# Cross-attention on one core: where in a step the product of queries and key weights stands

### Which function is being tuned?

```python
x = x + xattn(layernorm(x), ctx)      # x: 64 x 64 x 256, ctx: 64 x 256 x 192
x = x + causal_attn(layernorm(x))
x = x + moe_ffn(layernorm(x))         # 8 experts, top 2

def xattn(x, ctx):                    # 16 heads of 64
    q, k, v = x @ Wq, ctx @ Wk, ctx @ Wv
    sim = einsum('bhid,bhjd->bhij', q, k) * 64 ** -0.5
    return softmax(sim) @ v (heads joined) @ Wo + bo
```

### What does the change do?

The early unit goes from behind the scores to behind the values, and the late unit from behind the values to the end of TensorE's step, behind the transposes, the product with the values and the output projection. On ScalarE the copy of a late unit's high part goes from its own step to the head of the next one, and that of an early unit from the head of the step to behind the copy of the values. On VectorE the subtractions of an early unit go behind those of the projection; those of a late unit already stood in the next step, behind the row maximum, and stay there. The first tile keeps its order. No work is added or taken away, and the waits are the same ones.

```diff
--- before.py
+++ after.py
@@ -526,8 +526,6 @@
                             absorb(*late[:3], two_banks=True)
                             if EARLY_WK + p < PAIRS:
                                 turn_wk(EARLY_WK + p)
-                        elif early is not None:
-                            absorb(*early[:3], two_banks=False)
                         if proj is not None:
                             if u == 1 and p == 0:
                                 pe.wait_ge(xt_done, t // 2 + 2)
@@ -542,8 +540,8 @@
                                 pe.wait_ge(s_ctx, 3 * t + 3)
                                 pe.wait_ge(s_rem, t + 1)
                             values(n, u, p)
-                        if late is not None and not first:
-                            absorb(*late[:3], two_banks=False)
+                        if early is not None and not first:
+                            absorb(*early[:3], two_banks=False)
                         if p == PAIRS - 1 and u == 0 and look:
                             turn_x(t // 2 + 1)
                         if (not first if p < LAG_T else cur):
@@ -582,6 +580,8 @@
                                 x for q in range(PAIRS) for x in hi_lo(
                                     ot_hi[:, q, :], ot_lo[:, q, :], wo_hi[:, q * D:(q + 1) * D],
                                     wo_lo[:, q * D:(q + 1) * D])]).then_inc(y_mm, 1)
+                        if late is not None and not first:
+                            absorb(*late[:3], two_banks=False)
 
                 pe.wait_ge(s_const, CONSTS)
                 for _ in range(WARM):
@@ -650,9 +650,11 @@
                         cur, w = not drain, p % 2
                         proj = projection(t, u, p, first, look, drain)
                         early, late = [absorption(t, u, p, first, look, drain, k) for k in (False, True)]
-                        if early is not None:
-                            absorbed_hi(*early, two_banks=first)
+                        behind = unit_behind(t, u, p, first, look, drain)
+                        if behind is not None:
+                            absorbed_hi(*behind, two_banks=False)
                         if first:
+                            absorbed_hi(*early, two_banks=True)
                             absorbed_hi(*late, two_banks=True)
                             if EARLY_WK + p < PAIRS:
                                 wk_hi_copy(EARLY_WK + p)
@@ -676,8 +678,8 @@
                                 keep_values(k, t, k)
                         elif cur:
                             keep_values(n, t, p)
-                        if late is not None and not first:
-                            absorbed_hi(*late, two_banks=False)
+                        if early is not None and not first:
+                            absorbed_hi(*early, two_banks=False)
                         if p == PAIRS - 1 and u == 0 and look:
                             xt_hi_copy(t // 2 + 1)
                         if w == 1 and (not first if p < LAG_PV else cur):
@@ -740,10 +742,10 @@
                             absorbed_lo(*late[:3], two_banks=True)
                             if EARLY_WK + p < PAIRS:
                                 wk_lo_copy(EARLY_WK + p)
-                        elif early is not None:
-                            absorbed_lo(*early[:3], two_banks=False)
                         if proj is not None:
                             q_lo(*proj)
+                        if early is not None and not first:
+                            absorbed_lo(*early[:3], two_banks=False)
                         if first and p == 0:
                             split_wv()
                             rem_lo(0, 0)
```

### Where does the old version spend its time?

The page is one execution under the profiler, slowest core; times in us unless marked ns, Lnnn a source line. Parts: engine busy times, 40 slices in busy tenths (PEclk is TensorE's granted clock), DMA queues, the critical chain, the costliest instruction groups (busy, mean ns, idle before and its releaser), DMA issues. The chain is left out here.

```text
span 2462.8 us, 55962 instructions
## 1 busy us (share of the span) xinstructions
PE 2246.8 (91%) x18992; PEld 2002.1 (81%) x18992; DVE 1602.1 (65%) x3655; ACT 1290.3 (52%) x3906; POOL 842.3 (34%) x1022
## 2 busy tenths in 40 slices
PE   7999999999999999999999699999999984999996
PEld 6888888888888888888888599999999972888885
DVE  6666656665656565656565688898898857545442
ACT  4554555455545454555454466666667640445442
POOL 2332333332323333333323222222222230667664
PEclk8999999999999999999999899999999995999998
DMA  3000000000000000000000400000000011433434
GB/s 109 18 19 13 21 24 18 9 26 17 26 9 26 17 26 9 26 17 26 9 13 6 146 10 10 17 17 9 17 17 9 18 44 37 97 78 77 102 53 103
DMA packets 61946, 82.52 MB, mean 34 GB/s; under 512 B 9936, under 2 KB 45520, under 8 KB 61808
## 3 DMA queue, kind: packets, MB, share of 16 engines
q1 hardware_dynamic: 48912, 63.46, 8.1%
q0 software_dynamic: 12960, 18.12, 4.4%
HBM read 59.80 MB, written 25.96 MB: 35 GB/s over the span
## 5 line engine op out<-in xcount | busy, mean ns | idle before, releaser
L411 POOL TENSOR_TENSOR p_sb<-p_sb,rinv 128x512 f32<-128x512 f32 x256 | 279.0, 1090 | 906.9 <-DVE rinv L760 906.9
L668 ACT ACTIVATE p_sb<-s_ps,nmax 128x256 f32<-128x256 f32 x512 | 238.1, 470 | 282.0 <-DVE nmax L735 278.8
L757 DVE COPY pt_sb<-t_ps 128x512 f32<-128x512 f32 x256 | 176.9, 691 | 191.4 <-PE t_ps L554 190.7
L918 POOL TENSOR_TENSOR sp_sb<-sp_sb,srinv 128x512 f32<-128x512 f32 x128 | 133.1, 1040 | 426.2 <-DVE srinv L1112 426.2
L735 DVE TENSOR_REDUCE nmax<-s_ps 128x2 f32<-128x512 f32 x256 | 176.4, 689 | 156.8 <-PE s_ps L65 155.2
L65 PE MATMUL qk_ps<-q_sb,wkt_hi 128*128 128x256 f32 x496 | 142.4, 309 | 102.8 <-DVE qk_hi L57 95.2
L65 PEld LDWEIGHTS qk_ps<-q_sb,wkt_hi 128*128 128x128 f32 x496 | 93.6, 189 | 165.8 <-DVE qk_hi L57 135.6
L1060 ACT ACTIVATE sp_sb<-sm_sb,snmax 128x128 f32<-128x128 f32 x512 | 199.4, 390 | 7.2 <-DVE snmax L1123 4.1
L46 ACT ACTIVATE q_sb<-m_ps 64x256 fp32r<-64x256 f32 x256 | 96.8, 378 | 195.2 <-PE m_ps L65 189.5
L45 ACT CAST qk_hi<-qk_ps 128x512 fp32r<-128x512 f32 x248 | 147.3, 594 | 70.9 <-PE qk_ps L65 65.2
L65 PE MATMUL s_ps<-cx_hi,qk_hi 128*128 128x256 f32 x512 | 165.3, 323 | 2.2 <-issue 2.2
(11 more groups left out here) (293 smaller groups left out, 7569.8 us busy)
## 6 DMA issues: line engine op xcount, KB each, us to landing
ctx_raw<-in_ctx_t SPq DMA_DIRECT2D x32, 256.0 KB, 2.8
ctx_raw<-in_ctx_t SPq DMA_DIRECT2D x64, 128.0 KB, 2.9
x_ring<-in_x SPq DMA_DIRECT2D x16, 256.0 KB, 2.8
x_mid<-x_ring SPq DMA_DIRECT2D x16, 256.0 KB, 2.2
xn<-f_xn SPq DMA_DIRECT2D x16, 256.0 KB, 2.2
acc<-x_sb SPq DMA_DIRECT2D x16, 256.0 KB, 2.3
e_raw<-in_gate SPq DMA_DIRECT2D x8, 512.0 KB, 3.9
e_raw<-in_up SPq DMA_DIRECT2D x8, 512.0 KB, 4.8
```

The lines of the kernel that those rows point to most:

```text
L411: nc.gpsimd.tensor_tensor(prob, prob, inv, ALU.mult).then_inc(norm_done, 1)
L668: ex = nc.scalar.activation(p_sb[:, k, b * J:(b + 1) * J], s_ps[1 - w][:, b * J:(b + 1) * J], ACT.Exp, bias=nmax[:, k, b:b + 1], scale=1.0 ...
L757: nc.vector.tensor_copy(pt_sb[:, (p - 3) % 4, :], t_ps[:]).then_inc(t_done, 1)
L918: nc.gpsimd.tensor_tensor(prob, prob, inv, ALU.mult).then_inc(norm_done, 1)
```

### How long did it take before?

| | before |
|---|---|
| median time | 2470.9 us |
| the profiled execution: time, span | 2464.55 us, 2462.8 us |
| granted TensorE clock, mean of the span | 0.974 |
| TensorE matmul (PE) busy | 2246.8 us (91%) |
| TensorE weight loads (PEld) busy | 2002.1 us (81%) |
| VectorE (DVE) busy | 1602.1 us (65%) |
| ScalarE (ACT) busy | 1290.3 us (52%) |
| GpSimd (POOL) busy | 842.3 us (34%) |
| 60 to 1340 us, cross-attention: PE, DVE, ACT busy of 1280 us | 1183.58, 791.40, 649.90 us |
| granted clock from 60 to 1340 us | 1.00 |

### What was expected?

TensorE's queue was taken to bound the cross-attention, its idle being the one-bank wait. Waits of 7.2 us a pair, 1.8 us staying or new, left 5.3 us times 15, about 79 us: 2392 us, range 2376 to 2418.

### Faster or slower?

The edit saved 4.2% of the run time.

The kernel after took 2366.6 us (median of 4 runs, 2363.73 to 2368.32), the one before 2469.87 us (2466.5 to 2471.3): a ratio of 0.9583, 95% interval 0.9566 to 0.9599, 103 us less.

A forecast was written before the change was run, and what follows sets the result against it.

The forecast's parts named there:

- The cause: Cross-attention: TensorE's queue is the path, its idle nearly all one PSUM bank wait, 95.2 us in 120 instances.
- The waits in steps with one product go: Cross-attention, six waits a pair of tiles, 0.39 to 1.44 us each: 1.6 us of other TensorE work should cover them.
- The steps with two products: Two odd steps a pair: some 0.4 us stays early, 0.4 us late, and a new wait of about 1.0 us.
- what the old waits cost: TensorE's bank waits before: 6.35 us a pair, 9.0 us by the weight loads, say 7.2 us in lost issue.
- The slower end: ScalarE's head copy and delayed early rounding hold each step about 0.2 us: 240 steps, some 2515 us; slower 0.03.

### Why was the prediction right in its mechanism and wrong in its size?

**The cause, and it was forecast.** Most steps have one product of queries and key weights, the late one, which stood behind the values; two steps of each pair of tiles (1 and 3 of the odd one) also have an early one, which stood behind the scores. TensorE's queue sets the time of the cross-attention, and its idle time was the wait of these products to write one PSUM bank again. The change puts TensorE's other work between the values and the late product: the transposes and the product with the values in an odd step, 1.6 us, and in an even step the transposes alone, 0.36 us between starts (in step 4 with the output projection). The matmuls' waits went from 120 of 95.2 us in all to 30 of 16.5 us, a pair of tiles from 83.03 to 76.17 us, and the kernel from 2469.87 to 2366.6 us. With the late product and its copy moved, and the early product left in its place, it took 2372.93 us; with ScalarE's copy moved alone the ratio was 1.0004 (0.9994 to 1.0013); with both products behind the values, so that nothing stands between them, it took 2524.66 us. So it is the place on TensorE that counts, and the work it puts ahead of the wait. The wait itself can't be dropped: the Trainium skill, "PSUM — Partial Sum Buffer", section "PSUM bank collisions raise a hardware error", wants semaphores to guard a bank against a write by TensorE while another engine reads it. No run here drops that guard; the runs move the write or change its bank.

**The waits in steps with one product go, as the bank is still free just after VectorE's row maximum: right but for one.** In step 3 of an even tile, which had waited 1.44 us, the subtractions still follow the row maximum (0.68 us, from 589.53) at once, and the bank is free 0.5 us before TensorE wants it. That room was not in the forecast's terms: by the gaps between starts the wait was 1.60 us, and 1.6 us of work would have just covered it. VectorE gave the rest, as its copy of the transposed probabilities no longer waited 0.50 us for TensorE; no run takes this apart from the move. Five of the six such waits of a pair are gone. The sixth, in step 6 of the even tile, had only the 0.36 us of the transposes put ahead of it: it was 0.55 us by the starts, and 0.20 us are left.

**The steps with two products: right in kind, the sizes off both ways.** The forecast kept 1.8 us a pair: 0.4 us at the early product of step 3, 0.4 us at the late one there, and a new wait of 1.0 us in step 1. By the gaps between starts they are 0.56, 0.13 and 0.77 us (the rows have 0.39 us, none, and 0.70 us). With the 0.20 us of step 6, which the forecast did not keep, that is 1.66 us: the sum comes near in part by luck, as the errors offset each other.

**The step that failed: what the old waits cost.** This term of the sum was sized too small. The forecast took 6.35 us a pair of recorded idle and 9.0 us by the weight loads, and guessed 7.2 us of lost time between them. The starts show 7.70 us lost at the eight waits before. Another 0.65 us was lost that no row calls a wait: in the groups of units and scores the second starts 0.22 to 0.23 us after the first where the first came behind a wait or behind the product with the values (514.52 to 514.75 for the scores), 0.20 us behind the transposes, and 0.12 us elsewhere. Before, an odd step with a wait paid that at the late product and again at the scores; after, it pays it once, at the late product, and the 144 gaps of the scores fell from 18.46 to 17.39 us while those of the units grew by 0.42 us. The sum by the forecast's own form is then 7.70 + 0.65 - 1.66 = 6.69 us a pair, with 0.17 us in other gaps 6.86 us, and 15 times that is 103 us. The forecast had 5.3 us and 79 us. Of the 24 us between them, about 17 are the old waits with their second gap, 2 the waits that stay, 2 to 3 the other gaps, and 1.5 a slip in the sum: 7.2 - 1.8 is 5.4 and not 5.3. (The slower end had one too: 240 steps of 0.2 us come to 2519 and not 2515 us.)

**Why the recorded idle is too short.** At a wait the gap between two starts grew by 7.70 / 8 = 0.96 us on average, where the rows say 0.80 us. The Trainium skill, "Perfetto Trace Analysis", section "Tensor Engine Instruction (MATMUL, LD_WEIGHTS)", says that the reported end of a matmul is an estimate and not observed. The trace agrees in this: matmuls of 0.28 us start 0.12 us apart, so each row's end lies 0.16 us past the point where the next could have started, and an idle time counted from it is short by that much. A run of the kernel after with the early products in another, idle bank, so that neither they nor the late ones behind them wait, tests it: it took away 1.09 us of recorded idle a pair, 1.57 us by the starts, and the pair got 1.55 us shorter (the kernel 24.8 us, to 2341.78 us).

**The range.** 2376 to 2418 us was drawn around 79 us with 16 us on the lower side. The weight loads' row alone, 135.6 us before, bounded the old waits at 9.0 us a pair, and (9.0 - 1.8) times 15 would have been 108 us. The range should have reached down to 2363 us.

### What carries over to other kernels?

Where one engine's queue is the path and one bank or buffer is written again and again, lay other work of that queue between two writes, as much as the turn of the buffer takes (here copy and subtractions behind a row maximum); moving only the reader's side gave nothing here. Price a wait of TensorE by the gap between matmul starts against the same gap where nothing waits, and not by the idle time in a wait row, which here was short by a sixth; the weight loads' idle lay above what was gained, both for the whole change ((135.6 - 28.9) / 15 = 7.1 us a pair against 6.86) and in the run with the other bank (1.7 against 1.55). And look at both sides of what is moved: a group behind a wait, the transposes or the product with the values pays a second, small gap that no row calls a wait, and an engine that the moved work stood in front of, here VectorE behind the transposes, gets its input sooner.

### What did the runs show of the hardware that was not expected?

In the run with both products behind the values TensorE stood idle 2.23 us in step 1 and 1.57 us in step 3 of every odd tile, and at times the granted clock then dropped for some 3 us, while TensorE was at work again. Windows of that run; columns are length, busy of PE, PEld, DVE, ACT and POOL, granted clock, share and GB/s of the DMA:

```profile
442.10:445.30 3.20, 3.20 (x39) 2.94 (x38) 1.28 (x3) 0.68 (x2) 1.90 (x2) 0.50 0.00 0
517.00:520.00 3.00, 3.00 (x40) 2.55 (x38) 0.86 (x2) 0.58 (x1) 0.76 (x1) 0.52 0.00 0
529.00:532.00 3.00, 2.47 (x42) 2.24 (x43) 1.32 (x4) 0.75 (x2) 0.20 (x1) 1.00 0.00 0
```

0.50 is the lower of the two levels (1.2 of 2.4 GHz). At 516.52 the idle time of 2.23 us in step 1 ended, and the clock fell at about 517.1. From the transposes at 517.10 to the next scores at 519.98 it then took 2.88 us, where the same stretch of the kernel before took 1.61 us (512.91 to 514.52), and the pair took 87.0 us where one without such a stretch took 85.5. At 441.04 it was the idle time of 1.57 us in step 3 that had ended, and the clock fell at 442.0. It didn't come every time: there are eight such stretches from 60 to 1300 us, four behind step 1 and four behind step 3, and the same idle times of the other pairs, as that of step 3 before 529.53, left the clock at 1.00. Of 14 windows of 86 us from 96 to 1300 us four show a mean of 0.96, with two stretches each, and ten 1.00. Seven pairs at 1.5 us, and the eighth stretch behind the last turn, are about 12 of the 49 us by which its profiled execution was slower than that of the kernel before (2514.03 and 2464.55 us). The other three executions took 10 to 12 us more at a lower mean clock; that they had more of these stretches is an estimate from their clock, as they have no trace. In the kernel before, which stands idle up to 1.56 us in every odd tile, the clock from 60 to 1340 us was 1.00. So the longest idle time alone does not tell the two apart; what does wasn't tried.

The bank of the output projection stands idle in steps 1 and 3. Lending it to the early products there was worth another 24.8 us, with TensorE's order as in the kernel after.
